# Relative scores of four neighbouring heads interleaved in DRAM, their writes begun by ScalarE, and the first steps of three stages divided

## What was changed

The tile rel holds four heads of a group side by side per element ([group, position, head] instead of [head, position]), so that a group's write is one run of 4 x 129 numbers per partition, and its read one run of 4 x 128; ScalarE writes rel, and VectorE reads shifted, with a stride of four elements. ScalarE begins each group's write, one group after its copy (the last two together). SyncE asks for the mask of batch b+2 when the masked scores of batch b are done, ahead of its wait for the sums. The first step of Layer 2, of Layer 3's attention and of the mixture stage is divided into parts (marks "a" to "e"), which are laid between the last steps of the stage before. Hunks of the same kind for the other engines of the mixture stage, and repeated edits, are left out.

```diff
@@ -120,6 +120,7 @@
         step(i * 2 + 1, 1)
         step(i * 2 + 2, 0)
     step(B - 5, 1)
+    yield B - 5
     step(B - 4, 0)
     yield B - 4
     step(B - 3, 1)
...
@@ -159,12 +160,11 @@
 
 def in_two_phases(engine, step):
 
-    step(-1, 1, main=False)
-    yield -1
     with engine.Fori(0, (B - 2) // 2) as i:
         step(i * 2, 0)
         step(i * 2 + 1, 1)
     step(B - 2, 0)
+    yield B - 2
     step(B - 1, 1, front=False)
 
 
...
@@ -1710,8 +1710,8 @@
         wp, sinT, bp, rw, rr = weights.wp, weights.sinT, weights.bp, weights.rw, weights.rr
         pz = sb("pz", [128, DT, 2, S])
         qrT = sb("qrT", [128, DT, S])
-        rel = sb("rel", [128, H, S + 1])
-        shifted = sb("shifted", [128, H, S])
+        rel = sb("rel", [128, 4, S + 1, 4])
+        shifted = sb("shifted", [128, 4, S, 4])
         mask_add = sb("mask_add", [128, S])
         att, masked = sb("att", [128, H, S]), sb("masked", [128, H, S])
         q_bias, r_bias = sb("q_bias", [128, DT]), sb("r_bias", [128, DT])
...
@@ -1786,18 +1786,11 @@
             load_x(v_, v_)
             load_residual(v_, v_)
 
-        def write_group(b, u, r):
-            group = bounce[u][4 * r * PLANE:4 * (r + 1) * PLANE]
-            sp.wait_ge(rel_out, after(b * 4 + (r + 9)))
-            sp.dma_start(group.rearrange("(i s n) -> s i n", i=4, s=S),
-                         rel[:, 4 * r:4 * r + 4, :]).then_inc(rel_written[r], 16)
-
         def read_group(b, u, r):
             group = bounce[u][4 * r * PLANE:4 * (r + 1) * PLANE]
             sp.wait_ge(rel_written[r], after(b * 16 + 48))
-            sp.dma_start(shifted[:, 4 * r:4 * r + 4, :],
-                         group.rearrange("(i n) -> i n", i=4)[:, S:S + S * S].rearrange(
-                             "i (s j) -> s i j", s=S)).then_inc(rel_read[r], 16)
+            sp.dma_start(shifted[:, r, :, :].rearrange("p j i -> p (j i)"),
+                         group[4 * S:4 * S + 4 * S * S].rearrange("(s n) -> s n", s=S)).then_inc(rel_read[r], 16)
 
         def step(b, u, ahead=True, front=True, middle=True, tail=True):
             nu = 1 - u
...
@@ -1820,16 +1813,24 @@
                 sp.wait_ge(pv_done, after(b))
                 load_values(b + 1, nu)
             if ahead and relative:
-                for r in range(4):
-                    write_group(b, u, r)
+                if middle and (not isinstance(b, int) or b + 2 < B):
+                    sp.wait_ge(masked_ready, after(b * 4 + 4))
+                    load_mask(b + 2, u)
                 sp.wait_ge(att_ready, after(b * 4 + 8))
-                if middle and (not isinstance(b, int) or b + 2 < B):
-                    load_mask(b + 2, u)
                 for r in range(4):
                     read_group(b, u, r)
 
-        step(-2, 0, front=False, middle=False, tail=False)
-        yield -2
+        yield "a"
+        sp.wait_ge(ln.xn_ready, after(1))
+        load_x(2, 0)
+        yield "b"
+        yield "c"
+        yield "d"
+        if relative:
+            sp.wait_ge(att_ready, after(0))
+            for r in range(4):
+                read_group(-2, 0, r)
+        yield "e"
         yield from in_deep_phases(sp, step)
         for u in range(2):
             sp.wait_ge(x_stored[u], after(16 * B // 2))
...
@@ -1909,7 +1914,7 @@
                 dve.wait_ge(s_done, after(b * 4 + (r + 1)))
                 dve.wait_ge(prob_ready, after(b * 4 + (r - 3)))
                 dve.tensor_tensor(att[:, 4 * r:4 * r + 4, :], s_ps[r][:, :, :],
-                                  shifted[:, 4 * r:4 * r + 4, :], ALU.add).then_inc(att_ready, 1)
+                                  shifted[:, r, :, :].rearrange("p j i -> p i j"), ALU.add).then_inc(att_ready, 1)
 
             def times_mask(g):
                 heads = slice(4 * g, 4 * g + 4)
...
@@ -2051,13 +2061,24 @@
             act.wait_ge(pv_done, after(b))
             act.activation(pT[:, 4 * g:4 * g + 4, :], r_ps[0][:, :, :], ACT.Copy).then_inc(pT_ready_act, 1)
 
+        def write_group(b, u, r):
+            group = bounce[u][4 * r * PLANE:4 * (r + 1) * PLANE]
+            act.wait_ge(rel_out, after(b * 4 + (r + 9)))
+            act.dma_start(group.rearrange("(s n) -> s n", s=S),
+                         rel[:, r, :, :].rearrange("p n i -> p (n i)")).then_inc(rel_written[r], 16)
+
+        def relative_out(b, u, r):
+            act.wait_ge(rel_done, after(b * 4 + (r + 9)))
+            act.wait_ge(rel_written[r], after(b * 16 + 32))
+            act.activation(rel[:, r, 1:S + 1, :].rearrange("p n i -> p i n"), r_ps[r % 2][:, :, :], ACT.Copy).then_inc(rel_out, 1)
+            if r:
+                write_group(b, u, r - 1)
+            if r == 3:
+                write_group(b, u, r)
+
+
         def step_relative(b, u, ahead=True, front=True, middle=True, tail=True):
             masked_scores = lambda h: att[:, h, :]
-
-            def relative_out(r):
-                act.wait_ge(rel_done, after(b * 4 + (r + 9)))
-                act.wait_ge(rel_written[r], after(b * 16 + 32))
-                act.activation(rel[:, 4 * r:4 * r + 4, 1:S + 1], r_ps[r % 2][:, :, :], ACT.Copy).then_inc(rel_out, 1)
 
             if ahead:
                 copy_x(b + 2)
...
@@ -2106,9 +2127,19 @@
         yield "setup"
         act.wait_ge(weights.loaded, weights.LOADED)
         act.wait_ge(setup, after(n_setup))
+        yield "a"
+        yield "b"
+        copy_x(0)
+        yield "c"
+        if relative:
+            copy_queries(0)
+            copy_odd_keys(0, 0)
+        yield "d"
+        if relative:
+            for r in range(4):
+                relative_out(-2, 0, r)
+        yield "e"
         step = step_relative if relative else step_plain
-        step(-2, 0, front=False, middle=False, tail=False)
-        yield -2
         yield from in_deep_phases(act, step)
 
     def tensor(pe):
...
@@ -2260,9 +2291,18 @@
         yield "setup"
         pe.wait_ge(setup, after(n_setup))
         step = step_relative if relative else step_plain
+        yield "a"
+        yield "b"
         before.leave_banks(pe, -2)
-        step(-2, 0, front=False, middle=False, tail=False)
-        yield -2
+        transpose_x(0)
+        yield "c"
+        if relative:
+            queries(0)
+        yield "d"
+        if relative:
+            relative_scores(0, 0)
+            relative_scores(0, 1)
+        yield "e"
         before.leave_banks(pe, -1)
         for mark in in_deep_phases(pe, step):
             yield mark
...
@@ -2766,11 +2819,14 @@
 
         yield "setup"
         pe.wait_ge(weights.loaded, weights.LOADED)
+        yield "a"
+        yield "b"
         before.leave_banks(pe, -1)
-        for mark in in_two_phases(pe, step):
-            yield mark
-            pe.wait_ge(weights.split, len(weights.pieces))
-            before.leave_banks(pe, 0)
+        step(-1, 1, main=False)
+        yield "c"
+        pe.wait_ge(weights.split, len(weights.pieces))
+        before.leave_banks(pe, 0)
+        yield from in_two_phases(pe, step)
 
     return Stage(sync, gpsimd, vector, scalar, tensor, x_stored, None)
 
...
@@ -2822,7 +2878,9 @@
         with ExitStack() as group:
             align = stage_align_int8(k, group, x_in, path, x, (low_rank_weights, mixture_weights))
             relative = stage_attention(k, group, align, x, x4, "L2", 2, True, L2_weights, L2_projected, bounce)
-            run_stages(k, (align, relative), ((0, "setup"), (1, "setup"), (0, B - 4), (1, -2), (0, None), (1, None)))
+            run_stages(k, (align, relative), (
+                (0, "setup"), (1, "setup"), (0, B - 5), (1, "a"), (0, B - 4), (1, "b"), (0, B - 3), (1, "c"), (0, B - 2), (1, "d"),
+                (0, B - 1), (1, "e"), (0, None), (1, None)))
         k.clear_semaphores()
         early.close()
         with ExitStack() as group:
...
@@ -2831,7 +2889,8 @@
             plain = stage_attention(k, group, low_rank, x5, x6, "L3", 3, False, L3_weights, L3_projected)
             mixture = stage_mixture_ffn(k, group, plain, x6, out, mixture_weights)
             run_stages(k, (low_rank, plain, mixture), (
-                (0, "setup"), (1, "setup"), (0, B - 2), (1, -2), (0, B - 1), (1, -1), (0, None), (2, "setup"), (1, B - 1), (2, -1), (1, None), (2, None)))
+                (0, "setup"), (1, "setup"), (0, B - 3), (1, "a"), (0, B - 2), (1, "b"), (0, B - 1), (1, "e"), (0, None),
+                (2, "setup"), (1, B - 3), (2, "a"), (1, B - 2), (2, "b"), (1, B - 1), (2, "c"), (1, None), (2, None)))
         k.clear_semaphores()
 
 
...
```

More of the change, by code:

```diff
@@ L1860, in gpsimd @@
             pool.memset(zero[:, :], 0.0).then_inc(setup, 1)
-            pool.memset(rel[:, :, :], 0.0).then_inc(setup, 1)
+            pool.memset(rel[:, :, :, :], 0.0).then_inc(setup, 1)
         yield "setup"
-        step(-2, 0, front=False, middle=False, tail=False)
+        ln.inverse_root(pool, 0)
+        yield "a"
+        yield "b"
+        yield "c"
+        yield "d"
         pool.wait_ge(setup, after(n_setup))
-        yield -2
```

(40 more changed lines are left out.)

## The computation

```python
b, t, _ = x.shape                      # 16, 128, 256; 16 heads of 16
content = jnp.einsum('bthd,bThd->bhtT', q + r_w_bias, k)
rel = jnp.einsum('bthd,bThd->bhtT', q + r_r_bias, pe)
rel = _relative_shift(rel)             # pad a zero column, reshape (T+1, t), drop row 0, reshape back
attn = (content + rel) * (1.0 / math.sqrt(HEAD_DIM))
attn = attn * mask - 10000000000.0 * (1.0 - mask)
p = jax.nn.softmax(attn, axis=-1)
out = jnp.einsum('bhtT,bThd->bthd', p, v).reshape(b, t, DMODEL)
return out @ Wo + bo
...
x = x + jnp.tanh(g_xattn[2]) * _L2_xattn_ref(_layernorm(x, axis=-1), ctx_1024, mask, ...)
x = x + jnp.tanh(g_ffn[2]) * _L2_ffn_ref(_layernorm(x, axis=-1), ...)
x = x + jnp.tanh(g_xattn[3]) * _L3_xattn_ref(_layernorm(x, axis=-1), ctx_1024, ctx_1024, ...)
x = x + jnp.tanh(g_ffn[3]) * _L3_ffn_ref(_layernorm(x, axis=-1), ...)
```

## The kernel as it stood

| | before |
|---|---|
| median of 3 runs | 1729.91 us (1729.15 to 1732.5) |
| profiled execution's own time | 1728.48 us |
| its span in the trace | 1726.5 us |
| busy share of the span: TensorE / VectorE / ScalarE / GpSimd | 80% / 69% / 37% / 21% |
| ScalarE copies into rel, 128x512 | 64 of 592 ns (median), 952.0 to 1202.2 us |
| VectorE sums with shifted, 128x512 | 64 of 682 ns (median), 971.6 to 1217.1 us |
| score writes: issue / to landing | 64 of 258 KB, 406 ns / 5.1 us (medians) |
| score reads: issue / to landing | 64 of 256 KB, 360 ns / 4.2 us (medians) |

### One profiled run, no edit

The page is one execution under the profiler, slowest core; times in us unless marked ns, Lnnn a source line. Parts: engine busy times, 40 slices in busy tenths (PEclk is TensorE's granted clock), DMA queues, the critical chain, the costliest instruction groups (busy, mean ns, idle before and its releaser), DMA issues. The chain is left out here.

```text
span 1726.5 us, 32115 instructions
## 1 busy us (share of the span) xinstructions
PE 1383.3 (80%) x9721; PEld 1170.8 (68%) x9721; DVE 1188.2 (69%) x3120; ACT 640.5 (37%) x1786; POOL 368.0 (21%) x526
## 2 busy tenths in 40 slices
PE   5659999999999995626335677878698899799998
PEld 2338888888888885515212466666587788688887
DVE  7967777777877775885868477867454565455554
ACT  3422332333333232312201367656232767333322
POOL 6840000000000000000035244433232111122221
PEclk9879999999999997767655599989798999999999
DMA  6652112211221130775273488777222223100000
GB/s 195 216 156 63 39 40 53 62 38 39 60 54 39 38 73 18 220 124 133 70 201 106 117 188 183 178 172 165 72 74 64 64 84 89 38 19 18 18 18 19
DMA packets 220295, 156.05 MB, mean 90 GB/s; under 512 B 48107, under 2 KB 209852, under 8 KB 217725
## 3 DMA queue, kind: packets, MB, share of 16 engines
q1 hardware_dynamic: 188681, 124.03, 29.7%
q10 hardware_dynamic: 31540, 31.13, 6.4%
HBM read 108.32 MB, written 46.29 MB: 90 GB/s over the span
## 5 line engine op out<-in xcount | busy, mean ns | idle before, releaser
L984 DVE TENSOR_TENSOR moa_oe<-moa_mask,moa_ogT 128x1024 fp32r<-128x1024 bf16 x128 | 155.4, 1225 | 35.9 <-PE moa_k_ps L93 33.1
L91 PE MATMUL moa_k_ps<-moa_w_out_hi,moa_oe 128*128 128x256 f32 x512 | 150.5, 294 | 13.1 <-DVE moa_oe L984 13.1
L92 PE MATMUL moa_k_ps<-moa_w_out_lo,moa_oe 128*128 128x256 f32 x512 | 143.8, 281 | 0.0
L93 PE MATMUL moa_k_ps<-moa_w_out_hi,moa_oe 128*128 128x256 f32 x512 | 143.7, 281 | 0.0
L2190 PE MATMUL L_b_ps<-L_v,L_pT 128*128 128x128 f32 x1024 | 135.8, 293 | 0.6 <-issue 0.6
L2190 PEld LDWEIGHTS L_b_ps<-L_v,L_pT 128*128 128x128 f32 x1024 | 129.3, 207 | 6.2 <-issue 6.0
L1846 POOL TENSOR_TENSOR L_att<-L_masked,L_mask_add 128x512 f32<-128x512 f32 x64 | 81.3, 1270 | 149.0 <-DVE L_masked L1918 149.0
L91 PEld LDWEIGHTS moa_k_ps<-moa_w_out_hi,moa_oe 128*128 128x128 f32 x512 | 97.0, 190 | 22.0 <-issue 16.3
L2180 PE MATMUL L_r_ps<-ident,L_prob 128*128 128x128 f32 x512 | 77.0, 282 | 37.5 <-DVE L_pT L1902 30.5
L91 PE MATMUL moa_y_ps<-moa_w_value_hi,moa_xnT_hi 128*128 128x512 f32 x256 | 103.5, 404 | 0.0
L93 PE MATMUL moa_y_ps<-moa_w_value_hi,moa_xnT_lo 128*128 128x512 f32 x256 | 100.5, 392 | 0.0
(11 more groups left out here) (344 smaller groups left out, 3769.3 us busy)
## 6 DMA issues: line engine op xcount, KB each, us to landing
bounce<-L_rel SPq DMA_DIRECT2D x64, 258.0 KB, 5.1
moa_mask<-chosen SPq DMA_DIRECT2D x32, 512.0 KB, 6.3
L_shifted<-bounce SPq DMA_DIRECT2D x64, 256.0 KB, 4.2
L_values<-proj_v ACTq DMA_DIRECT2D x32, 136.0 KB, 2.7
L_v<-L_values SPq DMA_DIRECT2D x32, 136.0 KB, 2.9
ret_cT<-in_ctxT_pairs_dram SPq DMA_DIRECT2D x16, 256.0 KB, 2.9
ret_staged_values<-in_w_value_dram ACTq DMA_DIRECT2D x8, 512.0 KB, 4.2
ret_staged_outputs<-in_w_out_dram ACTq DMA_DIRECT2D x8, 512.0 KB, 3.9
```

The source lines that it names most:

```text
L91: pe.matmul(out, x_hi, w_hi, start=first, stop=False)
L92: pe.matmul(out, x_hi, w_lo, start=False, stop=False)
L93: return pe.matmul(out, x_lo, w_hi, start=False, stop=last)
L984: dve.tensor_tensor(oe[e % 2][:, :, :, :].rearrange("p a m s -> p a (m s)"), mask[:, e, :, :].rearrange("p m s -> p (m s)").unsqueeze(1).t ...
```

## On the chip

Change in run time: -0.44%.

The changed kernel takes 1722.39 us (median of 8 runs, 1718.92 to 1726.4) against 1729.68 us (8 runs, 1727.03 to 1734.88): ratio 0.9956, 95% interval 0.9943 to 0.997. The forecast was 1699 us (its own sum gives 1698), between 1678 and 1722: the measured median lies 0.39 us above the range, and the gain is 7.3 us where about 31 had been forecast.

The account below looks back on a forecast made before the run. The prediction took VectorE's once-per-batch stop to bound Layer 2, with TensorE (12.4 us a batch) the next bound. Its sum was 1730 - 24 - 8 = 1698 us; it stated 1699 us, between 1678 and 1722 us.

Parts of the forecast that it names:

- VectorE's stop for the mask: Layer 2: VectorE idles 2.46 us once per batch because the next mask is requested late; worth 2.7 us a batch.
- The stops go: Layer 2: moving score writes to ScalarE and loading the mask earlier should end VectorE's mask wait and ScalarE's key wait.
- 1.7 us a batch, 24 us: Layer 2: of 2.7 us a batch lost by VectorE, 1.7 us is gained over 14 batches, 24 us.
- ScalarE's freed stop for the keys: Layer 2: ScalarE's 45.3 us key wait over ten batches covers mostly waiting for TensorE and partly pays for four DMA issues.
- The longer runs: Transfers of one run of about 2 KB per partition may land sooner, but no wait on them ends last.
- the other side: Every-fourth-element access: if VectorE's adds double from 0.68 us, 64 cost 44 us, ending about 1740 us; slower given 0.10.
- The joints: Starts of Layer 2 and later stages: dividing first steps fills idle time, 5 us plus 3 us, 8 us in all.
- the later joints: Stage starts after Layer 2's: 3 us together; TensorE was busy 4.98 of 10 us at the last stage's start.
- the first joint: Start of Layer 2: VectorE idled 7.99 us at a stretch while first scores held the queues; 5 us gained.
- the part that should have brought 24 of the 32 us: Layer 2's batches: ending the mask and key waits gains 1.7 us a batch over 14 batches, 24 us.

## Review

### Why the prediction was wrong

**The main cause.** The change took VectorE's stop for the mask and ScalarE's for the keys out of Layer 2, but put two new loads into ScalarE's program there. Its score copies, written to every fourth element, went from 0.59 to 1.13 us, four a batch; and it had to wait for its copies and begin four writes. With the copies alone written in line (the relative scores then mixed between heads) the kernel took 0.9751 of the time before, with the writes alone given back to SyncE 0.9809; the change as made took 0.9956. Each of the two loads removed alone more than quadruples the gain, so these two loads are the cause. No run removed both. ScalarE was not full: it was busy 113.95 of 160 us in the middle of Layer 2 and waited 42.5 us for TensorE, while TensorE waited for its copies; the two held each other up in turn.

**Where the time lies: in TensorE's clock, which was not in the sum.** From Layer 2's first sum to its last TensorE executed 1436 matmuls before and after. Before, they took 195.57 of 245.5 us at a mean granted clock of 0.92 (1.00 is 2.4 GHz, 0.50 is 1.2 GHz); after, 215.62 of 254.6 us at 0.82. So its idle time fell by 10.95 us, as the freed stops should make it, and the same matmuls took 20.05 us longer. With the copies in line they took 188.59 of 211.0 us, with the writes given to SyncE 190.44 of 222.3 us, both at 0.93. In the changed kernel the clock fell to 0.50 nine times from 1030 to 1190 us, once for each of the nine output copies there; in the same stretch it fell five times in the kernel before, and four times with the writes given to SyncE and with the copies in line, where more batches pass. In one batch of the changed kernel, looked at closely, it was at 0.50 from 1093 to 1099 us; in the 3 us ahead of that TensorE had been busy for only 1.44 us, as it waited for ScalarE's last score copy (0.84 us) and for the copy of the attention's outputs (1.07 us). In the middle of Layer 2 a matmul of the output projection, which stands right behind these waits, took 634 ns (median) instead of 379. The length of a pause alone does not decide it: the kernel before paused for up to 3.3 us at once, with 0.94 in the middle of Layer 2, and with the copies in line TensorE still waited up to 0.7 us for the output copy, with 0.95. Why the clock falls in each of these batches of the changed kernel stays open, and as no run changed the clock alone, its own share is not told apart from that of the waits.

**"The stops go": right for the mask, half right for the keys.** The forecast was that the early mask load and the writes' removal from SyncE would end VectorE's stop for the mask (27.3 us in 160 us of Layer 2) and ScalarE's for the keys (45.3 us). The first went to nothing in every run with the early load. The second fell to 0.6 us in the changed kernel, but stood at 29.0 us with the heads apart and ScalarE still beginning the writes, and at 11.5 us with the copies in line. So moving the writes did not end it alone. With copies and sums in line the longer runs took it from 29.0 to 14.6 us; that in the changed kernel the rest is hidden behind ScalarE's own slower copies is likely, but not shown.

**"1.7 us a batch, 24 us": wrong as the change stands.** The time from the first sum of Layer 2 to the last became 9.1 us longer. The step that failed is the price of the new work in ScalarE's program. The prediction let ScalarE's freed stop for the keys pay for part of its four issues and put the rest at nothing, and it put the stride of the copies at nothing. It did not count the doubled copies, 34.6 us over the 64 (540 ns each), nor that all this stands directly ahead of the copy on which TensorE's output projection waits. TensorE's matmuls waited 9.8 us for that copy in the 160 us, where no such wait had been among the listed ones; but this wait is no measure of the cost, for with the copies in line it was still 7.2 us. In the runs, both strides together cost 2.61 points of the time before (about 45 us: 0.9695 with copies and sums in line, 0.9956 with the change), and the writes in ScalarE's program 1.47 points (25 us). The divided joints with the copies in line and the rest as changed gave 1.6 points more than the divided joints alone (0.9751 against 0.9912), about 28 us, so the forecast 24 us look right in size. That is luck: the early mask and the moved writes, with the heads apart, gave only 0.44 points (0.9868 against 0.9912, about 8 us and not clear of the noise).

**The longer runs: put at nothing, worth about 30 us.** The prediction said that the transfers may land sooner, but that no wait on them ends last. With copies and sums in line, one run per partition instead of four took the kernel from 0.9868 to 0.9695, 1.7 points. The prediction itself had named ScalarE's wait for the keys as one behind the score transfers, and it is this wait that shrank with them.

**The stride, named as the other side: the right danger on the wrong engine.** It was priced as a rival, at VectorE's sums, 44 us if each doubled, and allowed for only in the range. They went from 0.68 to 1.08 us, but ScalarE's copies went up more, 0.59 to 1.13 us, and they were most of what cost: with the copies alone in line 2.05 of the 2.61 points came back. What the sums' stride costs stays open. The sentence that nothing in the rows shows the cost was true, and was given too little weight. The Trainium skill, on the page "SBUF — State Buffer", section "Door 1: The DMA port swizzle", says that SBUF has lines of 16 bytes and that an access which goes on to a new line pays. The trace agrees in that a stride of four 32-bit elements, 16 bytes, was slower; no run here tried another stride, so the length of a line is not shown. It disagrees with the same paragraph where it calls a stride of 4 fp32 free: here it added 0.54 us to a copy and 0.39 us to a sum of 512 elements per partition.

**The joints: more than forecast, elsewhere.** The forecast was 5 us at the start of Layer 2 and 3 us at the others. With the divided first steps alone the kernel took 0.9912 of the time before, about 15 us less. In that trace the last sum of Layer 2 came only 0.6 us earlier than before (1216.5 against 1217.1), and the result of Layer 3's attention 8.9 us earlier (1496.2 against 1505.1 us); the two traces differ by 7.3 us in all, the timed runs by more. The term that was mis-sized is the later joints, 3 us. From the last sum of Layer 2 to the end the kernel before took 509.4 us, with the divided first steps alone 502.7 us, and changed as a whole 497.2 us: 6.7 and 12.2 us less. At the mixture stage's joint TensorE's busy time from 1490 to 1500 us rose from 4.98 to 7.73 us with the divided steps alone. The 5 us of the first joint are seen in the changed kernel, whose first sum starts 5.3 us earlier, but not with the divided steps alone, whose first sum starts 3.9 us later.

**Faster, but not by the way forecast.** That the kernel would be faster came true (0.9956, interval up to 0.997). But the part that should have brought 24 of the 32 us became slower, and it was the smaller term, the joints, that turned out larger than forecast and made up for it. So the direction came right by luck.

### What to carry to other kernels

When transfers get longer runs by interleaving data on the chip, price the stride on the engine that writes the tile as well as on the one that reads it, and ask what stands next in that engine's program: here the copies' stride alone cost 2.05 points, on an engine that was busy 71% of the time. Read the granted clock beside the idle time: TensorE was idle less than before, and still slower, because the same matmuls ran at 0.82 instead of 0.92. A transfer that an engine begins from its own result also makes it wait for that result; put it behind the work that another engine needs (0.5 points here), or give it to an engine that does not compute (1.47 points, with SyncE). Freed waits are only worth what the next chain leaves, so test the parts of a change apart: here the divided joints alone did better than the whole.

### What was not expected of the hardware

A copy of 128x512 from PSUM that writes every fourth 32-bit element takes 1.13 us instead of 0.59, and a sum that reads one operand so takes 1.08 us instead of 0.68. Score writes of one run per partition land in 2.7 us, against 5.1 in the kernel before and 4.2 with four runs begun by ScalarE (medians). TensorE's granted clock fell to 0.50 once a batch in the middle of Layer 2 of the changed kernel, nine times in 160 us, though none of its matmuls waited more than 1.1 us at once from 1030 to 1190 us. In the batches shown, an output copy with no wait ahead of it starts 0.23 us before the recorded end of the copy before it; behind a wait for that copy and the issues of the last writes it starts 0.45 us after.
